# Linear attention with features stationary and 34 moving columns per head pair

**Profile.** One profiled execution on the slowest core, in us unless ns is written; L12 is line 12 of the kernel. 1 busy time (PEld: TensorE's weight loads), 2 busy tenths in 40 slices (PEclk: granted clock), 3 DMA queues, 4 the chain that ended last, 5 costly groups with the idle time before them and its releaser, 6 DMA issues.

```text
span 289.9 us, 6021 instructions
## 1 busy us (share of the span) xinstructions
PE 275.8 (95%) x2074; PEld 267.0 (92%) x2074; DVE 225.0 (78%) x512; ACT 190.1 (66%) x391; POOL 117.0 (40%) x123
## 2 busy tenths in 40 slices
PE   7899999999999769999999999999999999999993
PEld 6888999999889659999999999999999999999992
DVE  2687797987899897979697795949779496927396
ACT  3787878969869353757494867749486675726280
POOL 2394765867668756500006060330406031045031
PEclk9999999999999999999999999999999999999999
DMA  7950349810202212351909356291835723011714
GB/s 218 349 218 2 111 160 332 300 71 0 72 3 95 89 38 88 92 183 33 293 34 273 116 178 214 75 256 74 258 124 177 223 83 107 3 32 44 246 45 145
DMA packets 27223, 39.54 MB, mean 136 GB/s; under 512 B 6609, under 2 KB 20823, under 8 KB 27200
## 3 DMA queue, kind: packets, MB, share of 16 engines
q1 hardware_dynamic: 24480, 35.11, 38.3%
q0 software_dynamic: 2304, 3.86, 4.0%
q10 hardware_dynamic: 416, 0.27, 0.3%
HBM read 29.59 MB, written 10.52 MB: 138 GB/s over the span
## 4 chain that ended last, share of the span: by engine, by line
PE 73%; DVE 12%; ACT 8%; issue 2%; DMA 2%; POOL 1%; SPq 0%; DVEq 0%; POOLq 0%
PE bank L856 66%; DVE h_lo L1264 4%; PE bank L1181 2%; DVE h_hi L1475 2%; DMA raw<-in_attw 2%; PE bank L1168 2%; DVE res L1571 1%; ACT xn L591 1%; ACT num L663 1%; ACT den L660 1%; PE bank L879 1%; PE bank L1220 1%; PE bank L987 1%; POOL o_lo L486 1%; DVE slot L1373 1%
## 5 line engine op out<-in xcount | busy, mean ns | idle before, releaser
L543 POOL DMA_INDIRECT ybuf<-yw,meta x32 | 35.0, 1092 | 111.7 <-ACT yw L804 104.4
L1475 DVE CAST h_hi<-h 128x320 fp32r<-128x320 f32 (+1 forms) x96 | 30.8, 321 | 31.2 <-ACT h L685 30.9
L1264 DVE TENSOR_TENSOR h_lo<-h,h_hi 128x320 fp32r<-128x320 f32 (+1 forms) x96 | 47.3, 493 | 3.3
L856 PE MATMUL bank<-h_hi,ew_hi 128*128 128x320 f32 x128 | 40.7, 318 | 0.0
L856 PE MATMUL bank<-xe_hi,ew_hi 128*128 128x320 f32 x128 | 40.0, 313 | 0.0
L856 PE MATMUL bank<-xe_lo,ew_hi 128*128 128x320 f32 x128 | 39.5, 309 | 0.0
L856 PE MATMUL bank<-h_hi,ew_lo 128*128 128x320 f32 x128 | 39.5, 309 | 0.0
L856 PE MATMUL bank<-h_lo,ew_hi 128*128 128x320 f32 x128 | 39.5, 308 | 0.0
L856 PE MATMUL bank<-xe_hi,ew_lo 128*128 128x320 f32 x128 | 39.5, 308 | 0.0
L1264 DVE TENSOR_TENSOR ew_lo<-raw,ew_hi 128x1024 fp32r<-128x1024 f32 x32 | 39.0, 1220 | 0.2
L685 ACT ACTIVATE h<-bank,bexp 128x320 f32<-128x320 f32 x64 | 31.8, 531 | 9.9 <-PE bank L856 4.9
(11 more groups left out here) (210 smaller groups left out, 835.8 us busy)
## 6 DMA issues: line engine op xcount, KB each, us to landing
raw<-in_wch SPq DMA_DIRECT2D x36, 512.0 KB, 6.5
xbuf<-pre SPq DMA_DIRECT2D x1, 2580.0 KB, 10.9
xg<-xbuf SPq DMA_DIRECT2D x8, 320.0 KB, 6.3
ybuf<-pre SPq DMA_DIRECT2D x1, 2048.0 KB, 16.4
yk<-ybuf SPq DMA_DIRECT2D x4, 512.0 KB, 5.7
raw<-in_attw SPq DMA_DIRECT2D x6, 256.0 KB, 5.7
raw_ad<-in_adw SPq DMA_DIRECT2D x9, 160.0 KB
res<-in_x SPq DMA_DIRECT2D x4, 256.0 KB, 6.8
```

The costliest lines, as they stand in the source:

```text
L543: g.indirect_dma_start(out=ybuf, out_offset=bass.IndirectOffsetOnAxis(ap=idx, axis=0), in_=yw[par][:, j, :], in_offset=None, bounds_check= ...
L856: ins = pe.matmul(dst, w, m, start=start and n == 0, stop=stop and n == len(pairs) - 1)
L1264: return v.tensor_tensor(dst, src, hi, ALU.subtract)
L1475: v.tensor_copy(h_hi[:, m, 0:n], src[:, 0:n]).then_inc(h_hi_done, 1)
```

**Old kernel.**

| | before |
|---|---|
| median of 3 runs | 292.46 us |
| profiled execution's own time | 291.73 us |
| its span | 289.9 us |
| TensorE matmul busy | 275.8 us (95%) |
| weight load busy | 267.0 us (92%) |
| VectorE busy | 225.0 us (78%) |
| ScalarE busy | 190.1 us (66%) |
| GpSimd busy | 117.0 us (40%) |
| granted TensorE clock, mean | 0.999 |

**Computes.**

```python
q_prime = relu(einsum('bhnd,fd->bhnf', q, Wqf))
k_prime = relu(einsum('bhnd,fd->bhnf', k, Wkf)) * attention_mask[:, None, :, None]
kv = einsum('bhnf,bhne->bhfe', k_prime, v)
qkv = einsum('bhmf,bhfe->bhme', q_prime, kv)
k_sum = sum(k_prime, axis=2)
qk_sum = einsum('bhmf,bhf->bhm', q_prime, k_sum)[..., None]
out = qkv / (qk_sum + 1e-08)
out = out.transpose(0, 2, 1, 3).reshape(B, Sq, H) @ Wo.T + bo
```

**Modification.** The feature maps become the stationary operand. Key-values are eight blocks of two heads: 128 feature rows, and 34 columns (per head 16 values and one mask column) that move. They come out with features on the partitions, so the turn of the key-values is gone. In the outputs, query features are stationary (128 features by 128 tokens) and the 34 key-value columns move; tokens lie on the partitions. The denominator is one column per head; VectorE adds the epsilon, inverts 128x16 and multiplies straight from PSUM. The result is turned by four transposes ahead of the output projection.

```diff
+HV = HD + 1
...
+            order += [("to", b - 1, 0)]
         order += [("qf", b, j) for j in range(4)]
         order += [("tc", b + 1, 0)]
-        order += [("kv", b, j) for j in range(2)]
+        order += [("kv", b, 0)]
         if b:
             order += [("wo", b - 1, 0)]
-        order += [("tkv", b, j) for j in range(2)]
         order += [("tx", b + 1, 0), ("k", b + 1, 0), ("v", b + 1, 0)]
         order += [("q", b + 1, 0)]
         if b:
             order += [("t2", b - 1, 0)]
         order += [("qkv", b, j) for j in range(2)]
     b = B - 1
-    order += [("kf", b, j) for j in range(4)] + [("lg", 0, 0)]
+    order += [("kf", b, j) for j in range(4)] + [("to", b - 1, 0), ("lg", 0, 0)]
     order += [("qf", b, j) for j in range(4)] + [("tlg", 0, 0)]
-    order += [("kv", b, j) for j in range(2)] + [("tkv", b, j) for j in range(2)]
+    order += [("kv", b, 0)]
     order += [("wo", b - 1, 0), ("pos", 0, 0)]
     order += [("qkv", b, j) for j in range(2)]
     bank = [n % 8 for n in range(len(order))]
 
-    order += [("t2", B - 2, 0), ("wo", B - 1, 0), ("lg", 1, 0), ("tlg", 1, 0), ("t2", B - 1, 0),
+    order += [("to", B - 1, 0), ("t2", B - 2, 0), ("wo", B - 1, 0), ("lg", 1, 0), ("tlg", 1, 0), ("t2", B - 1, 0),
               ("pos", 1, 0), ("lg", 2, 0), ("tlg", 2, 0), ("pos", 2, 0)]
-    bank += [5, 6, 7, 5, 6, 7, 5, 6, 7]
+    bank += [5 + n % 3 for n in range(10)]
...
-        num = [sb(f"num{j}", [P, S], F32, att) for j in range(2)]
-        den = [sb(f"den{j}", [P, S], F32, att) for j in range(2)]
-        rden = [sb(f"rden{j}", [P, S], F32, att) for j in range(2)]
-        o32 = sb("o32", [P, KD, S], F32, att)
+        den = sb("den", [P, TT, NH], F32, att)
+        rden = sb("rden", [P, TT, NH], F32, att)
...
-        v_hi = sb("v_hi", [P, TT, 4, P], F32R, att)
-        v_lo = sb("v_lo", [P, TT, 4, P], F32R, att)
+        v_hi = sb("v_hi", [P, TT, NH, HV], F32R, att)
+        v_lo = sb("v_lo", [P, TT, NH, HV], F32R, att)
         kf_hi, kf_lo = sb("kf_hi", [P, TT, 2, 512], F32R, att), sb("kf_lo", [P, TT, 2, 512], F32R, att)
         qf_hi, qf_lo = sb("qf_hi", [P, 8, S], F32R, att), sb("qf_lo", [P, 8, S], F32R, att)
-        kvm = sb("kvm", [P, 4, S], F32, att)
-        kvt_hi, kvt_lo = sb("kvt_hi", [P, 8, P], F32R, att), sb("kvt_lo", [P, 8, P], F32R, att)
+        kv_hi, kv_lo = sb("kv_hi", [P, 8, 2 * HV], F32R, att), sb("kv_lo", [P, 8, 2 * HV], F32R, att)
         att.close()
 
...
-        def kv_blocks(dst, b, j, i):
-
-
-            c = HD * (2 * j + i)
+        def kv_blocks(dst, b, i):
+
             half = slice(FD * i, FD * i + FD)
-            kept = lambda ap: ap.rearrange("p g (s x) -> p g s x", s=2)[:, :, :, c:c + HD]
-            return (kept(dst[half, j::2, :]),
-                    kept(ps[BANK[AT[("tkv", b, j)]]][half, :].rearrange("p (g x) -> p g x", g=4)))
+            cols = slice(HV * i, HV * i + HV)
+            return (dst[half, :, cols],
+                    ps[BANK[AT[("kv", b, 0)]]][half, 0:NH * HV].rearrange("p (c x) -> p c x", c=8)[:, :, cols])
 
...
                 for tt in range(TT):
                     for dst, m in ((v_hi, bcol[:, MK + TT * b + tt:MK + TT * b + tt + 1]),
                                    (v_lo, mask_lo[:, TT * b + tt:TT * b + tt + 1])):
-                        g.tensor_scalar(dst[:, tt, :, FD:P], ones[:, :].unsqueeze(1).to_broadcast([P, 4, FD]),
+                        g.tensor_scalar(dst[:, tt, :, HD:HV], ones[:, 0:NH].unsqueeze(2),
                                         m, None, ALU.mult).then_inc(vmask, 1)
...
 
-            def divide(b):
-
-                for j in range(2):
-                    n = 2 * b + j
-                    eng.wait_ge(qkv_copied, 4 * n + 4)
-                    eng.wait_ge(inverted, n + 1)
-                    g.tensor_tensor(o32[:, j, :], num[j][:, :], rden[j][:, :], ALU.mult).then_inc(divided, 1)
-                    eng.wait_ge(o_high, n + 1)
-                    g.tensor_tensor(o_lo[:, j, :], o32[:, j, :], o_hi[:, j, :], ALU.subtract).then_inc(o_split, 1)
-
             def add_bo(b):
                 eng.wait_ge(ln1_out, TT * b + TT)
...
             a.activation(gate_hi[:, :, :], gate_raw[:, :, :], ACT.Copy).then_inc(gate_hi_done, 1)
 
-            def quotients(b, js):
-
-                for j in js:
-                    full("qkv", b, j)
-                    bank = ps[BANK[AT[("qkv", b, j)]]]
-                    for i in range(2):
-                        a.activation(den[j][FD * i:FD * i + FD, :], bank[FD:P, S * i:S * i + S], ACT.Identity,
-                                     bias=DEN_EPS).then_inc(qkv_copied, 1)
-                    for i in range(2):
-                        a.activation(num[j][FD * i:FD * i + FD, :], bank[0:FD, S * i:S * i + S],
-                                     ACT.Copy).then_inc(qkv_copied, 1)
-
             def logits_copy(n):
                 full("lg", n)
                 lo, hi = ROUNDS[n]
                 c = lgt_column(n)
                 a.activation(lgt[:, c:c + (hi - lo) * P], ps[BANK[AT[("lg", n, 0)]]][0:E, 0:(hi - lo) * P],
                              ACT.Copy).then_inc(lg_copied, 1)
-
-            def quotients_hi(b, j):
-                eng.wait_ge(divided, 2 * b + j + 1)
-                a.activation(o_hi[:, j, :], o32[:, j, :], ACT.Copy).then_inc(o_high, 1)
 
             def gelu_groups(body, ms, n, bias):
...
                     ln1_apply(b + 1)
                 if last:
                     logits_copy(0)
                 features_hi("qf", queries, b, range(2))
-                if b:
-                    quotients_hi(b - 1, 0)
-                else:
+                if b == 0:
                     ln1_sqrt(1)
                 features_hi("qf", queries, b, range(2, 4))
-                if b:
-                    quotients_hi(b - 1, 1)
                 if not last:
                     turned_hi("tc", ct_hi, b + 1)
-                for j in range(2):
-                    full("kv", b, j)
-                    a.activation(kvm[:, 2 * j:2 * j + 2, :], ps[BANK[AT[("kv", b, j)]]][:, :], ACT.Copy).then_inc(kv_copied, 1)
+                full("kv", b)
+                if b == 0:
+                    eng.wait_ge(kv_zeroed, 2)
+                for i in range(2):
+                    dst, src = kv_blocks(kv_hi, b, i)
+                    hi_done(a.activation(dst, src, ACT.Copy))
                 if b == 0:
                     ln1_apply(1)
                 if b + 2 < B:
                     ln1_sqrt(b + 2)
-                for j in range(2):
-                    full("tkv", b, j)
-                    for i in range(2):
-                        dst, src = kv_blocks(kvt_hi, b, j, i)
-                        hi_done(a.activation(dst, src, ACT.Copy))
                 if last:
...
@@ -965,43 +925,27 @@
 
                 eng.wait_ge(v_split, TT * b + TT)
                 eng.wait_ge(vmask, 4 * b + 4)
-                for j in range(2):
-                    bank = bank_of(("kv", b, j))
-                    for i in range(2):
-                        g = 2 * j + i
-                        pairs = []
-                        for tt in range(TT):
-                            done("kf", b, 2 * tt + g // 2)
-                            c = (g % 2) * S
-                            pairs += split3(v_hi[:, tt, g, :], v_lo[:, tt, g, :],
-                                            kf_hi[:, tt, g // 2, c:c + S], kf_lo[:, tt, g // 2, c:c + S])
-                        ins = mm(bank[:, i * S:i * S + S], pairs)
-                    full(ins)
-
-            def turn_key_values(b):
-                for part in range(2):
-                    done("kv", b, part)
-                    for j in range(2):
-                        bank = bank_of(("tkv", b, j))
-                        for g in (2 * part, 2 * part + 1):
-                            ins = pe.transpose(bank[:, g * P:g * P + P], kvm[:, g, j * P:j * P + P], ident)
-                        if part:
-                            full(ins)
+                bank = bank_of(("kv", b, 0))
+                for c in range(8):
+                    pairs = []
+                    for tt in range(TT):
+                        done("kf", b, 2 * tt + c // 4)
+                        f = slice((c % 4) * P, (c % 4) * P + P)
+                        pair = lambda t: t[:, tt, 2 * c:2 * c + 2, :].rearrange("p h x -> p (h x)")
+                        pairs += split3(kf_hi[:, tt, c // 4, f], kf_lo[:, tt, c // 4, f],
+                                        pair(v_hi), pair(v_lo))
+                    ins = mm(bank[:, 2 * HV * c:2 * HV * c + 2 * HV], pairs)
+                full(ins)
 
             def attend(b):
-                done("tkv", b, 1)
-                if b == 0:
-                    eng.wait_ge(kvt_zeroed, 2)
-                for j in range(2):
-                    bank = bank_of(("qkv", b, j))
-                    for i in range(2):
-                        g = 2 * j + i
-                        done("qf", b, g)
```

(114 more changed lines are left out.)

**Estimate beforehand.** The prediction took TensorE to bound the kernel where the change acts. Per batch 10.6 + 0.44 - 5.8 - 0.87 = +4.4 us, over four batches +17.5; 292.5 + 17.5 - 2.5 = 307.5 us, predicted as 307, between 300 and 312.

**After the run.** Change in run time: +13.5%.

| | before | after |
|---|---|---|
| median | 292.52 us (4 runs, 292.39 to 293.44) | 331.87 us (4 runs, 330.29 to 333.81) |
| ratio | | 1.1345 (95% interval 1.1303 to 1.1387) |
| profiled execution's own time | 291.73 us | 330.29 us |
| its span | 289.9 us | 328.5 us |
| mean granted TensorE clock | 0.999 | 0.917 |

The change costs 39.4 us, over twice the 15 us that were forecast. In all that follows, executions more than 1.5% above the fastest of the same kernel are named but stand in no median and no comparison. First the page of the kernel after: span, busy times of the engines, the tenths by slice of 8.2 us, and the shares of the chain of work that ended last. The last line alone is the clock by slice of the kernel before.

What follows compares the result with a forecast made beforehand.

Steps and rivals of the forecast that it cites:

- The direction: Whole kernel: slower by over 0.2%, chance 0.90.
- the count of matmuls: Key-values and outputs: 96 narrow matmuls a batch at 0.11 us, 10.6 us, replace 48 that took 5.8 us.
- busy throughout at full granted clock: TensorE from 66 to 80 us, before the change; so the time between successive matmuls counts.
- shorter waits of TensorE: Waits for xt_lo behind the attention (2.2 us) and smaller ones for the quotients shorten, giving back about 2.5 us.
- The strongest way to the other side: 128-column loads at 0.06 us a matmul make the 96 cost what the 48 did: 288.5 us; faster, chance 0.08.

**Why the prediction was wrong.**

The kernel went from 292.5 to 331.9 us, 39.4 us slower. Two causes of about equal size make it up: TensorE's granted clock, which falls to half in stretches behind the narrow matmuls (21.1 us come back when the same matmuls move 238 columns), and the doubled number of matmuls (another 20.1 us go when half of them are left out). The rest of the new layout gives about 2 us back. The forecast had the second and third and lacked the first, which is why it missed.

**The direction and the count of matmuls were right.** The forecast was 307 us, slower because 48 matmuls of 256 columns a batch become 96 of 34 columns that each load 128 fresh weight columns, at an estimated 0.11 us each. In the trace they start 0.11 us apart (0.112 us over a run of them) while the clock is high. The Trainium skill ("TensorE: Matmul & The Clock Gate", section "LDWEIGHTS (loading the stationary operand)") gives a load's time as the column count over 1.2, in ns, which is an estimate of 107 ns for 128 columns; the distance of 112 ns lies within 5 ns of it, while the loads' own records last 192 ns and overlap.

With both products widened to 238 columns, at a clock of 0.989 and above, the kernel took 310.8 us. Less the 3 us that 384 matmuls at 0.12 in place of 0.112 us add, that is about 308 us, within 1 us of the forecast. With half of those matmuls left out as well it took 290.7 us, so the added count costs about 20 us (192 x 0.12 us would be 23 us; 2.1 us of new waits for the quotients take part of that back) and the rest of the layout gives 2 us back.

**The step that failed: TensorE's clock.** The prediction took "busy throughout at full granted clock" from the kernel before and let it stand for the kernel after; its sum has no term for the clock, and neither have its range and its rival. This is the main cause of what was missed, and as large as the count: the mean granted clock fell from 0.999 to 0.917. Over a span of 328.5 us that is (1 - 0.917) x 328.5 x 2 = 55 us at 1.2 GHz (twice, because a stretch at half clock lowers the mean by half its length). A matmul of 256 columns starts 0.213 us behind the last one there, against 0.12 us, so by estimate 55 us of such work hold about 24 us of loss. The widened kernel says the same: 21.1 us less, and 3 us of its own cost on top. Moving 238 columns in place of 34, with nothing else changed, took the kernel from 331.9 to 310.8 us. Narrowing the products of the kernel before to 34 columns, with as many matmuls, took it from 292.5 to 298.0 us though it did less. So the narrow products bring the clock down, and neither their doubled number nor a wait is needed for it. More of them in a row did it more surely: of eight runs of 24 in the narrowed kernel three ended at the low clock, of eight runs of 48 in the changed one all did (the last also began there). A small part may be the work of waits: of the 55 us, 3.3 us stand right behind TensorE's wait of 2.2 us for xt_lo (the low half of the rows that routing and shared expert read), and the widened kernel's two low stretches stand behind waits of 1.8 and 2.2 us. In the kernel before the same 2.2 us wait left the clock at 1.00, and no run takes a wait away, so that part stays open.

**What the loss hits.** In the first three batches each run of 48 narrow matmuls starts at full clock, falls to half before or at its end, and the low level lasts on through the work behind: 512-column matmuls of the key features at 0.43 us in place of 0.23, the output projection in 2.7 in place of 1.5 us. In the last batch only a projection lies between the two narrow runs, and the clock stayed low from 110.4 to 130.7 us: the outputs took 10.2 us for work that takes 5.4 at full clock. Each product brings about half of it: widened alone, either one left 322.6 us.

**Why the trace of before misled.** PE busy was 95% of the span before and 96% after, and TensorE waited 4.5 us between 16 and 150 us after the change. The Trainium skill ("TensorE: Matmul & The Clock Gate", section "What's actually happening") says that the clock follows how busy TensorE has been recently, and its section "Loop structure matters more than you think" that back-to-back matmuls keep it up. Here back-to-back matmuls, with no wait between them, went from 0.11 to 0.21 us apart; where page and measurement differ, the measurement decides. Issuing without a gap is not what the clock followed in this kernel; how much the matmuls moved made the difference.

**The waits and the side engines.** The forecast gave 2.5 us back through shorter waits of TensorE. In the traces its waits from 16 us to the same point of the program went from 6.3 us (to 110 us) to 5.0 us (to 150 us), and stood at 5.7 us with both products widened: half of what was forecast, or less. They also changed in other places than forecast. The wait for xt_lo, of which part was to go, stayed at 2.2 us; the waits for the quotients' low half (1.9 us) went, and the one for xn in the first batch grew from 0.3 to 1.8 us (xn is the normed input of the next batch's queries). So the closeness of 308 us to the forecast sum is in part luck: what made up the rest isn't traced. No wait of TensorE shows that ScalarE's 17.7 us and GpSimd's 17.6 us of saved work moved anything else.

**The strongest way to the other side**, loads that go ahead at 0.06 us a matmul, did not occur: none of the narrow matmuls started less than about 0.11 us behind the last in the runs of 48. (By the prediction's own terms that way adds up to 288.3 us, not 288.5.)

What stays open: how narrow a product may be before the clock falls; only 34, 238 and 256 columns were run.

**What to carry to other kernels.**

When a change makes the moving operand of a TensorE-bound stage narrow, price it twice: by the distance between matmuls, which with 128 fresh weight columns each was 0.11 us for 34 moving columns and 0.12 us for 238, and by the granted clock, which took the surrounding work to nearly twice its time here. Of two layouts with equal products, the one that keeps the small operand stationary and moves the long one was faster by 39 us here, and by 18 us even when the clock was held up with columns moved for nothing. In a trace after such a change read the granted clock by slice before anything else, as PE's busy share was 95 and 96% either way here.

**What the runs showed of the hardware.**

- 128-column fp32r weight loads: matmuls of 34 columns start 0.112 us apart, of 238 and 256 columns 0.12 us. At the low clock 34 and 256 columns both take 0.213 us.
- The granted clock fell to 0.50 with TensorE issuing without a gap, in the kernel after (110.2 us) and in the kernel before with its products narrowed (33.6 us), and it rose again behind matmuls of 256 columns (130.7 us) without any pause.
- Adding work made the kernel faster: seven times the moving columns, 331.9 to 310.8 us.
- VectorE's reciprocal took 1743 ns for 128x256 and 253 ns for 128x16, and its multiply of 128x256 straight from PSUM 424 ns, where GpSimd's from SBUF had taken 743 ns.
